# Window attention: scores per head on quarters of the TensorE array, transposes on halves of its rows

**Profiler page.** How to read it: one execution, slowest core, us unless ns; L and a number is a source line. 1 busy time by engine, 2 the same in 40 slices (tenths; PEclk the granted TensorE clock), 3 DMA queues, 4 the chain that set the end, 5 groups by cost and what they waited for, 6 DMA issues and landing times.

```text
span 3180.2 us, 122538 instructions
## 1 busy us (share of the span) xinstructions
PE 2764.8 (87%) x50728; PEld 1929.1 (61%) x50728; DVE 2049.8 (64%) x3858; ACT 2068.1 (65%) x4353; POOL 481.4 (15%) x625
## 2 busy tenths in 40 slices
PE   0089999999999688999898999989998999999886
PEld 0067777777777555664664655646646556566463
DVE  3568888888888624647557557466475574674665
ACT  0067777777777556758658667576586585775764
POOL 3022222222222200001011011010010110100101
PEclk9999999999999899999999999999999999999998
DMA  6822222222222200001010010010010100100001
GB/s 122 140 57 63 63 63 64 66 64 63 63 63 66 88 17 17 13 22 32 4 31 26 9 32 17 18 32 9 26 32 3 32 21 14 32 15 20 21 7 28
DMA packets 146428, 124.83 MB, mean 39 GB/s; under 512 B 106064, under 2 KB 139856, under 8 KB 144336
## 3 DMA queue, kind: packets, MB, share of 16 engines
q1 hardware_dynamic: 137936, 101.19, 14.1%
q0 software_dynamic: 8192, 19.28, 1.9%
HBM read 81.86 MB, written 38.54 MB: 38 GB/s over the span
## 4 chain that ended last, share of the span: by engine, by line
PE 39%; ACT 11%; DVE 10%; issue 4%; DMA 0%; DVEq 0%; POOL 0%; POOLq 0%; ACTq 0%; SPq 0%
PE bank L979 39%; ACT gate_t L869 4%; ACT var_rstd L854 3%; DVE gate_t L1204 2%; DVE ffn_hidden L1240 2%; ACT gate_u L878 2%; DVE gate_u L1200 2%; DVE gated L1214 1%; DVE ffn_y L1236 1%; ACT squares L846 1%; ACT var_rstd L857 1%; ACT mlp_in L834 1%; DVE tokens_front L1229 1%; DVE mixer_tokens L1180 1%; ACT mixer_out L888 1%
## 5 line engine op out<-in xcount | busy, mean ns | idle before, releaser
L815 POOL TENSOR_TENSOR out_chunk<-tokens_tail,ffn_o 128x448 f32<-128x448 f32 x112 | 116.3, 1039 | 1844.1 <-DVE ffn_o L1245 1844.1
L979 PE MATMUL bank<-mlp_in,weights 64*128 64x448 f32 (+1 forms) x672 | 227.9, 597 | 64.5 <-DVE tokens_front L1229 26.0
L625 DVE TENSOR_REDUCE max<-bank 98x16 f32<-98x784 f32 x256 | 248.2, 970 | 42.2 <-PE bank L544 42.2
L628 DVE TENSOR_TENSOR shifted<-bank,max 98x784 f32<-98x784 f32 x256 | 250.0, 976 | 32.8
L979 PEld LDWEIGHTS bank<-forward_twiddles,dft 128*96 128x96 f32 x1600 | 194.7, 165 | 112.0 <-DVE gate_t L1204 61.7
L979 PE MATMUL bank<-forward_twiddles,dft 128*96 128x128 f32 x1600 | 215.9, 278 | 30.5 <-DVE gate_t L1204 21.6
L470 ACT ACTIVATE probsT<-bank 113x392 f32<-113x392 f32 x512 | 229.5, 510 | 16.8 <-PE bank L555 4.5
L869 ACT ACTIVATE gate_t<-bank,weights 96x256 f32<-96x256 f32 (+1 forms) x416 | 207.5, 552 | 46.2 <-PE bank L979 46.2
L1258 DVE SCALAR_TENSOR_TENSOR tokens_tail<-bank,bn_offset_col,tokens_tail 128x490 f32<-128x490 f32 (+1 forms) x112 | 76.4, 683 | 242.5 <-PE bank L979 242.4
L544 PEld LDWEIGHTS bank<-k,q 64*98 64x98 f32 x4096 | 204.1, 163 | 44.0 <-issue 44.0
L979 PE MATMUL bank<-wa,mixer_tokens 128*49 128x96 f32 x4096 | 192.0, 261 | 43.5 <-DVE mixer_tokens L1180 43.5
(11 more groups left out here) (117 smaller groups left out, 5882.0 us busy)
## 6 DMA issues: line engine op xcount, KB each, us to landing
x_stats_in<-x_dram SPq DMA_DIRECT2D x32, 588.0 KB, 9.8
x_group<-x_dram SPq DMA_DIRECT2D x256, 73.5 KB, 2.5
x_residual<-x_dram SPq DMA_DIRECT2D x256, 73.5 KB, 1.9
x_mid<-x_mid_group POOLq DMA_DIRECT2D x256, 73.5 KB, 2.1
xmid_chunk<-x_mid SPq DMA_DIRECT2D x224, 84.0 KB, 2.1
out_dram<-out_chunk SPq DMA_DIRECT2D x224, 84.0 KB, 1.9
forward_twiddles<-twiddles_dram SPq DMA_DIRECT2D x1, 1600.0 KB, 6.6
inverse_twiddles<-twiddles_dram SPq DMA_DIRECT2D x1, 1568.0 KB, 10.4
```

What stands on the lines that cost most here:

```text
L625: nc.vector.tensor_reduce(top, src, AX.X, ALU.max).then_inc(mxs.sem, 1)
L628: nc.vector.tensor_tensor(p[0:2 * WT, b, :, :, :, 0:WT].rearrange("p r w s t -> p r (w s) t"), src, top.unsqueeze(3).to_broadcast([2 * WT, ...
L815: nc.gpsimd.tensor_tensor(ob[:, k % 2, :], xb[:, tok], o16[:, k % 2, :], ALU.add)\
L979: return nc.tensor.matmul(dst, lhs, rhs, start=start, stop=stop)
```

**Old kernel.**

| | before |
|---|---|
| median of 3 runs | 3184.23 us (3183.32 to 3185.8) |
| profiled execution, its own time | 3181.88 us |
| its span | 3180.2 us |
| TensorE matmul, busy | 2764.8 us (87%) |
| TensorE weight load, busy | 1929.1 us (61%) |
| VectorE, busy | 2049.8 us (64%) |
| ScalarE, busy | 2068.1 us (65%) |
| from 240 to 1220 us: TensorE, VectorE, ScalarE busy | 937.23, 754.61, 720.90 of 980 us |
| granted TensorE clock, same stretch | 0.98 |

**Computes.**

```python
xn = _bn(x, gamma1, beta1)
qkv = _conv1x1(xn, qkv_w, qkv_b)
q, k, v = (_windows(t) for t in jnp.split(qkv, 3, axis=1))   # (B, 4, 64, 49, 12)
scale = 1.0 / jnp.sqrt(jnp.asarray(C, x.dtype))
attn = jax.nn.softmax(jnp.einsum('bhnqd,bhnkd->bhnqk', q, k) * scale, axis=-1)
o = jnp.einsum('bhnqk,bhnkd->bhnqd', attn, v)
o = _conv1x1(_unwindows(o), proj_w, proj_b)
x = shortcut + o
```

**Modification.** The scores are computed one head at a time: a matmul has 49 query columns as its weights, and head h2 lands on partitions 64 x h2 to 64 x h2 + 48, so that each matmul uses one quarter of the array. Rows 49 to 63 are not written, so the four score banks are zeroed once, and VectorE works on partitions 0 to 112 in place of 0 to 97. A transpose takes one head (49 partitions, one half of the array's rows), and head h2 goes to bank T[h2] instead of row half r to T[r]. The four matmul batches of transposes of a group become two, each filling both banks, and each waits for both exponentials of the batch before.

```diff
 def exps(u, e, t):
-    b, r = divmod(t, 2)
+    b, h2 = divmod(t, 2)
     ...
-    nc.scalar.activation(pt[PROW, e, r, :, b, :, :].rearrange("p h w t -> p w h t"),
-                         T[r][PROW, 0:2 * W4 * WT].rearrange("p (w h t) -> p w h t", w=W4, h=2),
+    nc.scalar.activation(pt[PROW, e, :, h2, b, :, :],
+                         T[h2][PROW, 0:2 * W4 * WT].rearrange("p (r w t) -> p r w t", r=2, w=W4),
                          ACT.Exp, scale=SCALE).then_inc(exs.sem, 1)
 ...
 # scores(u, e, b)
-            ins = nc.tensor.matmul(psum[0:2 * WT, 2 * b + r, n * 2 * WT:(n + 1) * 2 * WT],
-                                   q[own, e, b, n, :, :].rearrange("p h t -> p (h t)"),
-                                   k[own, e, b, n, :, :].rearrange("p s t -> p (s t)"),
-                                   start=True, stop=True)
+            for h2 in range(2):
+                ins = nc.tensor.matmul(psum[64 * h2:64 * h2 + WT, 2 * b + r,
+                                            n * 2 * WT:(n + 1) * 2 * WT],
+                                       q[own, e, b, n, h2, :],
+                                       k[own, e, b, n, :, :].rearrange("p s t -> p (s t)"),
+                                       start=True, stop=True)
 ...
-def transposes(u, t):
-    b, r = divmod(t, 2)
+def transposes(u, b):
     pe.wait_ge(sub.sem, sub.done(u, b))
-    pe.wait_ge(exs.sem, exs.done(u, t - 2))
-    for n in range(W4):
-        ins = nc.tensor.transpose(T[r][:, n * 2 * WT:(n + 1) * 2 * WT],
-                                  p[0:2 * WT, b, r, n, :, :].rearrange("p s t -> p (s t)"),
-                                  c("ident")[0:2 * WT, 0:2 * WT])
-    ins.then_inc(tps.sem, 1)
+    pe.wait_ge(exs.sem, exs.done(u, 2 * b - 1))
+    pe.nop(nofuse=True)
+    for r in range(2):
+        for n in range(W4):
+            at = (W4 * r + n) * WT
+            for h2 in range(2):
+                rows = slice(64 * h2, 64 * h2 + WT)
+                ins = nc.tensor.transpose(T[h2][:, at:at + WT],
+                                          p[rows, b, r, n, :, :].rearrange("p s t -> p (s t)"),
+                                          c("ident", rows)[:, rows])
+                if r and n == W4 - 1:
+                    ins.then_inc(tps.sem, 1)
 ...
 # group(u, e) on TensorE
     transposes(u, 0)
-    transposes(u, 1)
     if more:
         project_qk(u + 1, 1 - e)
         project_v(u + 1, 1 - e)
-    transposes(u, 2)
-    transposes(u, 3)
+    transposes(u, 1)
 ...
 # softmax_shift(u, b) on VectorE
-    src = psum[0:2 * WT, 2 * b:2 * b + 2, 0:4 * W4 * WT // 2].rearrange("p r (a k) -> p r a k", k=WT)
+    src = psum[PROW, 2 * b:2 * b + 2, 0:4 * W4 * WT // 2].rearrange("p r (a k) -> p r a k", k=WT)
 ...
+for n in range(4):
+    nc.vector.memset(bank[n][:, :], 0.0).then_inc(s_zero, 1)
```

More of the change, by code:

```diff
@@ L225, in build @@
         s_init2 = sem("attention_buffers_zeroed")
+        s_zero = sem("score_banks_zeroed")
         xg_s = step("xn_ready", 1, 2)
@@ L394, in build @@
             st2 = sb("x_mid_stats", [128, GROUPS, 6], at=part)
-            SA, SB = (0, 1), (2, 3)
             DEN, O, T = bank[4], bank[5], bank[6:8]
@@ L602, in group @@
                         project_v(u + 1, 1 - e)
-                    transposes(u, 2)
-                    transposes(u, 3)
+                    transposes(u, 1)
                     if before:
                         project_out(u - 1)
+                pe.wait_ge(s_zero, 4)
                 project_qk(0, 0)
@@ L621, in softmax_shift @@
                 def softmax_shift(u, b):
-                    src = psum[0:2 * WT, 2 * b:2 * b + 2, 0:4 * W4 * WT // 2].rearrange("p r (a k) -> p r a k", k=WT)
-                    top = mx[0:2 * WT, b, :, :]
+                    src = psum[PROW, 2 * b:2 * b + 2, 0:4 * W4 * WT // 2].rearrange("p r (a k) -> p r a k", k=WT)
+                    top = mx[PROW, b, :, :]
                     dve.wait_ge(sps.sem, sps.done(u, b))
@@ L627, in softmax_shift @@
                     dve.wait_ge(tps.sem, tps.done(u - 1, 2 * b + 1))
-                    nc.vector.tensor_tensor(p[0:2 * WT, b, :, :, :, 0:WT].rearrange("p r w s t -> p r (w s) t"), src,
-                                            top.unsqueeze(3).to_broadcast([2 * WT, 2, 2 * W4, WT]),
+                    nc.vector.tensor_tensor(p[PROW, b, :, :, :, 0:WT].rearrange("p r w s t -> p r (w s) t"), src,
+                                            top.unsqueeze(3).to_broadcast([64 + WT, 2, 2 * W4, WT]),
                                             ALU.subtract).then_inc(sub.sem, 1)
```

**Outcome.** New time over old: 0.9973, so close to no change.

The changed kernel takes 3176.37 us, the median of 7 runs (3167.88 to 3180.14), against 3184.23 us for 7 runs of the kernel before (3181.91 to 3185.82). The ratio is 0.9973, with a 95% interval of 0.9963 to 0.9984: faster by 5 to 12 us.

What follows compares the result with a forecast made beforehand. The prediction took a ring through four engines, not a full TensorE, to bound the attention stage. Copies of q starting 0.17 us earlier in 128 groups save 22 us, giving 3162 us, range 3128 to 3222.

Steps and rivals of the forecast that it cites:

- What sets the pace: Attention group of 7.11 us: a ring through four engines repeats and sets the pace, though TensorE looks full.
- The transposes: Transpose batch: loads of the two halves overlap, about 0.65 us instead of 0.89, so the product ends 0.24 us earlier.
- The later exponentials: ScalarE: exponentials wait for the whole batch, end at 706.98 instead of 706.85; q copies start 0.17 us earlier, not 0.24.
- The link that was left out: End of VectorE's subtraction (705.23) to first transposes (705.37): not among the two links the change was said to act on.
- The scores: Score matmuls on the ring: same columns per quarter in twice as many instructions, left at 1.72 us.
- The way to the other side: Transpose loads one after the other: 1.40 us a batch, 0.5 us more a group, 3248 us; slower had 0.33.
- a batch that still takes 0.89 us: Transposes whose loads overlap only so far: only the later exponentials remain, about 3196 us; slower had 0.33.

**Why the prediction missed the size.**

The change made the kernel 5 to 12 us faster, 7.9 by the medians; 22 were forecast. The main cause of the gain is the transposes on halves of the array's rows, which bring the copies of q 0.19 us closer to the first transpose of a group. The main cause of the shortfall is one line of the diff that was given no price: the empty instruction between the waits and each batch of transposes. With it the first transposes start 0.25 us after the subtraction that they wait for, on average, where it was 0.13, and this happens once in each of 128 groups.

**What sets the pace: right.** The forecast put the pace on a ring through the scores, VectorE's two operations, the first transposes, the next q and k product and its copies, and not on a full TensorE. After the change TensorE's busy time in the same 160 us fell from 159.79 to 152.15 us, by 4.8%, while a group became 1.3% shorter, which is the sum of the ring's links: 7.10 to 7.01 us. And an instruction that delayed the first transposes alone by 0.11 us, in the kernel before, made every group 0.09 us longer.

**The transposes: right in kind, a little short.** The forecast had the weight loads of the two halves overlap, a batch last 0.65 us instead of 0.89, and the q and k product behind it come 0.24 us earlier. The batch lasted 0.70, with sixteen loads of 128 columns in 0.60 us where eight had taken 0.70, and the product started 0.63 us after the first transpose (709.42 to 710.05) where it had been 0.82 (705.37 to 706.19): 0.19 us earlier. The Trainium skill's page "TensorEngine Tiling (Array Packing)", Key Properties, says that different tiles can load and multiply in parallel; the trace agrees, with those 0.60 us.

**The later exponentials: near by luck.** They were to start 0.72 us after the first transpose, since both banks now fill together, and to hold the copies of q to a gain of 0.17 instead of 0.24 us. They started 0.71 us after it, but they held nothing. The copies of q start 0.96 us after the product in both kernels (706.19 to 707.15, 710.05 to 711.01). ScalarE could have begun them sooner: behind other exponentials it starts the copies of v 0.15 us before those have ended (706.65 against 706.80), but the copies of q only as the exponentials end (711.01 against 711.02). So the gain of 0.19 on this link is the product's, and 0.17 came near it because a batch taken as too short and a hold that did not come cancel.

**The link that was left out: the step that failed.** The forecast said that the change acts on two links, the scores and the first transposes, and took the way from the end of the subtraction to the first transpose as it stood. That third link grew by 0.12 us on average (0.132 to 0.250). With the empty instruction added alone to the kernel before, nothing else touched, the same link went from 0.132 to 0.243 us, a group from 7.10 to 7.19, and the kernel became slower by 11.2 us (ratio 1.0041, 1.0025 to 1.0057). With it taken out of the changed kernel, and the first transpose of a batch on the whole array, the link was back at 0.137. The account closes by the measured links: 0.19 from the transposes and 0.02 from the scores, less 0.12, is the 0.09 us that a steady group lost. That makes 11.6 us in 124 groups, of which the profile's first groups gave back 2.

**The scores: nearly right.** They were left unchanged; the part on the ring became 0.02 us shorter, and VectorE's two operations stayed at 2.09 us. With the scores on quarters alone, and transposes of 113 columns on the whole array, the same part became shorter by the same 0.02 us, and the kernel was slower by 15.3 us (ratio 1.0051). So the scores carry little of the gain.

**The start.** The first three groups of the changed kernel's profile lasted 2.1 us longer together than before. The first two make 1.4 of it: their matmuls were slow for longer (a q and k product at 189.19 us took 1.58 us, later ones 0.89). TensorE had stood still for 13.5 us ahead of the first of them, 13.4 before. In each trace the records of the granted clock begin, at 1.00 (2.4 GHz), where the matmuls become fast: at 179.6 us before and 193.5 us after, which is 7.5 and 12.9 us after the first q and k product (172.10 and 180.56). In the kernel before with one empty instruction more, it was 11.9 us when that stood ahead of the first batch, and 3.3 when it stood ahead of the third. This scatters without the change, so that these 1.4 us come from the change isn't shown. The third group makes 0.7: its q and k product took 1.72 us with a pause of 0.51 us in it, whose cause stays open.

**The way to the other side.** Loads of the two halves one after the other did not happen. (The price for a batch that still takes 0.89 us was said as 3196 us; by the forecast's own terms it is 0.07 us a group, 9 us, and 3193.) Another way was near and not named: with the empty instruction gone and the first transpose of each batch on the whole array, the start came back to 0.14 us on average, but the change from whole array to halves put 0.20 us between the first and the second transpose, and the kernel took as long as before (ratio 1.0006, 0.9995 to 1.0018). The Trainium skill's page "TensorEngine Tiling (Array Packing)", Key Properties, says that a change of tiling mode drains TensorE; that run agrees, with those 0.20 us, where the first two transposes on the whole array were 0.135 apart.

**Open.** Whether a half-row transpose without the empty instruction would give back the whole 0.12 us was not tried. In the changed kernel the last matmul of the product with v ahead of the transposes (`attend`) ends at 709.310, after the subtraction (709.18), so the change of tiling may then show in its place. Nor was it tried to swap the two waits: the one for the subtraction sat on a register instruction (it works out the count for the second wait) in the kernel before and in the changed one, 0.09 us ahead of the first transpose even without the empty instruction. Why an empty instruction takes the time that it does stays open.

**What to carry to other kernels.**

List every instruction that a diff puts between a semaphore (the counter by which one engine waits for another) and the work that waits for it, and ask of each whether the semaphore is the last thing to come: an empty instruction there cost a group 0.09 us where TensorE had nothing else to do, and nothing where matmuls were still under way. When two things end at the same moment, as the exponentials and the product did here, look at how far behind each of them the next step starts in the other kernel before saying which one held it. A busy share of 99.9% didn't mean that TensorE set the pace; the start times of one turn, link by link, did say what a change was worth. Take the difference of a stage from that stage, when what runs ahead of it scatters by as much as the gain.

**What the runs showed of the hardware.**

- An empty instruction between a wait and a weight load on TensorE delayed the load by 0.085 us and the matmul by 0.11 us (0.203 against 0.093 after the same record), in the kernel before with that instruction added alone. Where matmuls were still under way it delayed nothing (0.87 us from one batch to the next, with it and without it).
- Weight loads of 128 columns into the two halves of the rows overlap: sixteen in 0.60 us, against eight in 0.70 us on the whole array.
- Going from a transpose on the whole array to one on a half of its rows took 0.20 us from start to start, with the first transpose of each batch on the whole array. Between the first two on the whole array it was 0.135 us, between later ones 0.084.
- ScalarE started the copies of v 0.15 us before the exponentials ahead of them had ended (706.65 against 706.80).
